# Whole fp32 matmuls in place of fp32r pairs in a recommendation tower, with thirteen held tables, four waits of GpSimd per turn, and a last turn in two tiles

## The edit

Held tables, one-hots and first layer's weights stay whole fp32, and each chunk or piece is one fp32 matmul; the high and low parts with their rounding and subtracting go, on ScalarE and VectorE. Thirteen tables are held in place of twelve. The one-hots have five buffers (four before), the rows and gram tiles have one buffer per tile of a turn (one for both before). VectorE now only compares, and ScalarE copies both halves of a gram. GpSimd waits within a turn at four places, before group 0 and 2 of either tile. In the last turn, tile 0 goes through the first and second layers (128 columns each) and then tile 1 does.

```diff
-NUM_HOT = 12
+NUM_HOT = 13
-    SLOTS = 4
+    SLOTS = 5
-        rows = sb("rows", [P, NR, D])
+        rows = [sb(f"rows{t}", [P, NR, D]) for t in range(2)]
-        gram = sb("gram", [P, NJ * P])
+        gram = [sb(f"gram{t}", [P, NJ * P]) for t in range(2)]
...
         def _(pool):
...
                         wait_rows_free(pool, s, t, g)
-                        if s > 0:
-                            wait_landed(s, t, g)
-                        if s > 0 and t == 0 and g == 1:
-                            pool.wait_ge(gram_done[1], 2 * s)
+                        if s > 0 and (t, g) == (0, 2):
+                            wait_gram(s - 1, 0)
+                        elif s > 0 and (t, g) == (1, 0):
+                            wait_gram(s - 1, 1)
+                        elif s > 0 and (t, g) == (1, 2):
+                            wait_landed(s, 1, 1)
+                        elif s > 0 and (t, g) == (0, 0):
+                            wait_landed(s - 1, 1, NG - 1)
...
         def _(dve):
-            turn(0, True, False)
-            with dve.Fori(1, TURNS - 1) as s:
-                turn(s, False, False)
-            turn(TURNS - 1, False, True)
-            rest_of_pairs(TURNS - 1)
+            for f in range(NH):
+                compare(0, f, True)
+            with dve.Fori(1, TURNS) as s:
+                for f in range(NH):
+                    compare(s, f, False)
...
         def _(act):
                     elif kind == "gram":
-                        copy_gram(act, copy, 0, s, *n, first)
+                        for h in range(2):
+                            copy_gram(act, copy, h, s, *n, first)
...
             def hot(s, u, first):
...
-                    for part in (hot_hi, hot_lo):
-                        if first:
-                            pe.wait_ge(hot_rounded if part is hot_hi else hot_split, f + 1)
-                        for c in range(HC):
-                            mm = nc.tensor.matmul(psum[:, bank, m * SB:(m + 1) * SB],
-                                                  part[0:HP_ROWS, f, c, :],
-                                                  onehot[f % SLOTS][0:HP_ROWS, c, :],
-                                                  start=(part is hot_hi and c == 0),
-                                                  stop=(part is hot_lo and c == HC - 1))
+                    for c in range(HC):
+                        mm = nc.tensor.matmul(psum[:, bank, (f % 2) * SB:(f % 2 + 1) * SB],
+                                              held[0:HP_ROWS, f, c, :], onehot[f % SLOTS][0:HP_ROWS, c, :],
+                                              start=(c == 0), stop=(c == HC - 1))
...
             def layer1_piece(o, c, n):
...
-                nc.tensor.matmul(o, w_hi, x_hi, start=(n == 0), stop=False)
-                nc.tensor.matmul(o, w_hi, x_lo, start=False, stop=False)
-                return nc.tensor.matmul(o, w_lo, x_hi, start=False, stop=(n == ZC))
+                return nc.tensor.matmul(o, w1_sb[0:rows_in, z, c * P:(c + 1) * P], x, start=(n == 0), stop=(n == ZC))
...
-            last_layer1(TURNS - 1)
-            layer2(TURNS - 1)
-            layer3(TURNS - 1)
+            begin_last(TURNS - 1)
+            for t in range(2):
+                last_layer1(TURNS - 1, t)
+                last_layer2(TURNS - 1, t)
+            last_layer3()
```

More of the change, by code:

```diff
@@ L3 @@
 from contextlib import ExitStack
-NUM_HOT = 12
+NUM_HOT = 13
 def dlrm_tower(nc, ids, dense, tables, ident, hot_ids, hot_tables, hot_rows, w1, b1, w2, b2, w3, out):
     fp32 = mybir.dt.float32
-    fp32r = mybir.dt.float32r
     i16 = mybir.dt.int16
@@ L30, in dlrm_tower @@
     HP_ROWS, HC = hot_rows.shape
-    SLOTS = 4
-    AHEAD = 4
+    SLOTS = 5
     N1, N2 = w1.shape[1], w2.shape[1]
@@ L36, in dlrm_tower @@
     ZC = len(FILL)
-    ZP = max(FILL)
     MOVED = 16 * len(PIECES)
     RELUS = C1 + C2
-    GROUPS = [list(range(g, min(g + 4, NR))) for g in range(0, NR, 4)]
+    ENDS = (0, 4, 7, 11, NR)
+    GROUPS = [list(range(a, b)) for a, b in zip(ENDS, ENDS[1:])]
     NG = len(GROUPS)
     IDS_A = SLOTS
-    HOT = [[f, f + 1] for f in range(0, NH - 2, 2)] + [[NH - 2], [NH - 1]]
+    HOT = [list(range(f, min(f + 2, NH))) for f in range(0, NH, 2)]
     assert NG == 4 and len(HOT) == 7 and C1 == 4 and C2 == 2
@@ L54, in dlrm_tower @@
     assert U % BANKS == 0
-    STEPS = (TILE0[:7] + [("round_pairs",)] + TILE0[7:] + [("layer", "1a"), ("gram", 0)] + TILE1[:1]
+    STEPS = (TILE0 + [("layer", "1a"), ("gram", 0)] + TILE1[:1]
              + [("layer", "1b")] + TILE1[1:3] + [("dense",)] + TILE1[3:] + [("layer", "2"), ("gram", 1), ("layer", "3")])
@@ L66, in sem @@
             return ctx.enter_context(nc.semaphore(name))
[L69 to L75, removed]
         idx = sb("idx", [P, TILES, NC], i32)
-        rows = sb("rows", [P, NR, D])
+        rows = [sb(f"rows{t}", [P, NR, D]) for t in range(2)]
         feats = sb("feats", [D, 2, P, NF])
-        dense_hi = sb("dense_hi", [D, SB], fp32r)
-        dense_lo = sb("dense_lo", [D, SB], fp32r)
-        gram = sb("gram", [P, NJ * P])
+        dense_sb = sb("dense_sb", [D, SB])
+        gram = [sb(f"gram{t}", [P, NJ * P]) for t in range(2)]
         pairs = sb("pairs", [P, ZC, SB])
-        pairs_lo = pairs[:, :, :].bitcast(fp32r)
-        pairs_hi = sb("pairs_hi", [P, ZC, SB], fp32r)
         h1 = sb("h1", [P, C1, SB])
@@ L90, in dlrm_tower @@
         ident_sb = sb("ident_sb", [P, P])
-        w1_hi = sb("w1_hi", [P, ZC + 1, N1], fp32r)
+        w1_sb = sb("w1_sb", [P, ZC + 1, N1])
         w2_sb = sb("w2_sb", [P, C1, N2])
@@ L95, in dlrm_tower @@
         b2_sb = sb("b2_sb", [P, C2])
-        hot_hi = sb("hot_hi", [P, NH, HC, D], fp32r)
-        onehot = [sb(f"onehot{n}", [P, HC, SB], fp32r) for n in range(SLOTS)]
+        held = sb("held", [P, NH, HC, D])
+        onehot = [sb(f"onehot{n}", [P, HC, SB]) for n in range(SLOTS)]
         hot_rows_sb = sb("hot_rows_sb", [P, HC])
         ids_b = sb("ids_b", [P, NH, SB], i16)
-        y = gram[64:65, 0:TURNS * SB]
+        y = gram[0][64:65, 0:TURNS * SB]
         psum = ctx.enter_context(nc.psum_tensor("psum", [P, 8, 512], fp32))
@@ L111, in dlrm_tower @@
         gathered = [[sem(f"gathered{t}_{g}") for g in range(NG)] for t in range(2)]
-        gathered_last = [[sem(f"gathered_last{t}_{g}") for g in range(NG)] for t in range(2)]
-        raw_in = [sem(f"raw_in{f}") for f in range(NH)]
+        held_in = [sem(f"held_in{f}") for f in range(NH)]
         ids_in = [sem(f"ids_in{n}") for n in range(2)]
@@ L117, in dlrm_tower @@
         weights_in = sem("weights_in")
[L118 to L127, removed]
+        w1_in = sem("w1_in")
+        dense_copied = sem("dense_copied")
         row_numbers = sem("row_numbers")
@@ L138, in dlrm_tower @@
         relu_out = sem("relu_out")
+        last_layer1_done = [sem(f"last_layer1_done{t}") for t in range(2)]
+        last_layer2_done = [sem(f"last_layer2_done{t}") for t in range(2)]
+        last_layer3_done = sem("last_layer3_done")
+        last_relu_out = sem("last_relu_out")
         y_out = sem("y_out")
@@ L157, in wait_rows_free @@
         def wait_rows_free(eng, s, t, g):
[L159 to L166, removed]
-        def copy_gram(eng, copy, h, s, t, first):
[L169 to L174, removed]
+            if s > 0:
+                wait_rows(eng, s - 1, t, g)
+        def copy_gram(eng, copy, h, s, t, first):
+            dst = gram[t][0:NJ, :].rearrange("i (j q h k) -> i j q h k", j=NJ, q=4, h=2)
+            if not first:
+                eng.wait_ge(pairs_in[t], MOVED * s)
             eng.wait_ge(gram_done[h], 2 * s + t + 1)
@@ L183, in move_pairs @@
                 eng.dma_start(pairs[p0:p0 + n * w, c, t * P:(t + 1) * P],
-                              gram[0:n, (j0 - 1) * P:(j0 - 1 + w) * P].rearrange(
+                              gram[t][0:n, (j0 - 1) * P:(j0 - 1 + w) * P].rearrange(
                                   "i (j b) -> i j b", j=w)).then_inc(pairs_in[t], 16)
@@ L201, in load_dense @@
                 wait_rows_free(sp, s, t, 0)
-                sp.dma_start(rows[:, 0, :], dense[2 * s + t, :, :]).then_inc(dense_in[t], 16)
+                sp.dma_start(rows[t][:, 0, :], dense[2 * s + t, :, :]).then_inc(dense_in[t], 16)
             def wait_gram(s, t):
-                if s == 0 and t == 0:
-                    sp.wait_ge(zeroed, 1)
-                elif t == 0:
+                if s > 0 and t == 0:
                     sp.wait_ge(mlp_b, 2 * s - 1)
@@ L215, in load_table @@
                 for a, b in ((0, 112), (112, HP_ROWS)):
-                    sp.dma_start(hot_raw[a:b, f, :, :], src[a:b, :, :]).then_inc(raw_in[f], 16)
+                    sp.dma_start(held[a:b, f, :, :], src[a:b, :, :]).then_inc(held_in[f], 16)
             sp.dma_start(hot_rows_sb[0:HP_ROWS, :], hot_rows).then_inc(hot_rows_in, 16)
@@ L229, in _ @@
                 load_table(f)
-            sp.dma_start(w1_raw, w1.rearrange("(c p) n -> p c n", p=P)).then_inc(raw_w1_in, 16)
```

(164 more changed lines are left out.)

## What the kernel has to compute

```
e = stack([tbl_f[ids[:, f]] for f in range(26)], axis=1)      # 2048 x 26 x 128, fp32
combined = concat([dense[:, None, :], e], axis=1)             # 27 features
z = einsum('bfd,bgd->bfg', combined, combined)[:, iu, ju]     # 351 pairs, upper triangle
h = concat([z, dense], axis=1)                                # 479
h = relu(h @ W_top1 + b_top1)                                 # 479 x 512
h = relu(h @ W_top2 + b_top2)                                 # 512 x 256
y = h @ W_top3                                                # 256 x 1
```

## The kernel as it stood

| | |
|---|---|
| time, median of 3 (lowest to highest) | 413.1 us (411.74 to 413.39) |
| the profiled execution: time, span | 414.71 us, 412.8 us |
| mean granted TensorE clock | 0.971 |
| PE busy | 354.5 us (86%) |
| DVE busy | 278.7 us (68%), of it 214.8 in 96 compares of 2282 ns |
| POOL busy | 222.2 us (54%), 224 gathers |
| ACT busy | 160.2 us (39%) |
| chain that ended last | PE 41%, DMA 19%, issue 14%, POOL 14%, DVE 8%, ACT 2% |

### Its profile

One profiled execution on the slowest core, in us unless ns is written; L12 is line 12 of the kernel. 1 busy time (PEld: TensorE's weight loads), 2 busy tenths in 40 slices (PEclk: granted clock), 3 DMA queues, 4 the chain that ended last, 5 costly groups with the idle time before them and its releaser, 6 DMA issues.

```text
span 412.8 us, 14516 instructions
## 1 busy us (share of the span) xinstructions
PE 354.5 (86%) x6416; PEld 330.3 (80%) x6416; DVE 278.7 (68%) x190; ACT 160.2 (39%) x271; POOL 222.2 (54%) x228
## 2 busy tenths in 40 slices
PE   0777768997988989899897989899997989998836
PEld 0767658996978988899797978899797989997635
DVE  2999697982669656992798376973799186932200
ACT  2356352343333453334433253334523353346302
POOL 5777423666247664666356664666465754665000
PEclk9999968998899999999999999999999999999979
DMA  7999313311133113311222113311331123211000
GB/s 171 263 251 281 96 27 101 94 47 44 45 98 89 38 49 103 95 44 44 89 75 71 44 55 102 91 46 44 100 87 52 44 59 98 59 44 50 14 18 2
DMA packets 22607, 33.30 MB, mean 81 GB/s; under 512 B 6111, under 2 KB 14943, under 8 KB 22587
## 3 DMA queue, kind: packets, MB, share of 16 engines
q1 hardware_dynamic: 15234, 18.26, 16.1%
q0 software_dynamic: 7168, 14.69, 13.7%
q10 hardware_dynamic: 186, 0.09, 0.1%
HBM read 29.93 MB, written 0.01 MB: 73 GB/s over the span
## 4 chain that ended last, share of the span: by engine, by line
PE 41%; DMA 19%; issue 14%; POOL 14%; DVE 8%; ACT 2%; SPq 1%; POOLq 0%; ACTq 0%; DVEq 0%
DMA rows<-table,idx 17%; POOL rows L272 14%; PE psum L478 14%; PE psum L504 9%; PE psum L561 7%; DVE onehot L297 4%; PE psum L493 3%; PE psum L517 3%; DVE hot_lo L284 3%; PE psum L518 3%; PE psum L519 2%; DMA lows<-table 2%; ACT feats L356 1%; SPq L183 1%; DMA pairs<-gram 1%
## 5 line engine op out<-in xcount | busy, mean ns | idle before, releaser
L272 POOL DMA_INDIRECT rows<-table,idx x224 | 222.0, 991 | 156.9 <-issue 64.7
L297 DVE TENSOR_TENSOR onehot<-ids_b,psum 125x2048 fp32r<-125x2048 int16 x96 | 214.8, 2282 | 14.8 <-PE psum L478 7.7
L356 ACT ACTIVATE feats<-psum 128x512 f32<-128x512 f32 (+2 forms) x120 | 81.2, 707 | 133.5 <-PE psum L478 106.2
L478 PE MATMUL psum<-onehot,hot_hi 125*128 125x256 f32 x768 | 111.0, 287 | 18.1 <-ACT hot_hi L356 10.5
L478 PEld LDWEIGHTS psum<-onehot,hot_hi 125*128 125x128 f32 x768 | 98.3, 191 | 22.7 <-issue 14.4
L478 PE MATMUL psum<-onehot,hot_lo 125*128 125x256 f32 x768 | 107.7, 283 | 0.0
L478 PEld LDWEIGHTS psum<-onehot,hot_lo 125*128 125x128 f32 x768 | 98.5, 190 | 1.0
L280 DVE COPY gram<-psum 26x416 f32<-26x416 f32 x64 | 37.4, 584 | 87.1 <-PE psum L504 84.3
L504 PE MATMUL psum<-feats 128*26 128x26 f32 x4096 | 48.0, 194 | 11.7 <-issue 8.2
L504 PEld LDWEIGHTS psum<-feats 128*26 128x26 f32 x4096 | 42.7, 105 | 19.1 <-issue 14.2
L493 PE MATMUL psum<-ident_sb,rows 128*128 128x128 f32 x240 | 38.3, 289 | 17.1 <-DMA rows<-table,idx 8.5
(11 more groups left out here) (24 smaller groups left out, 126.1 us busy)
## 6 DMA issues: line engine op xcount, KB each, us to landing
lows<-table SPq DMA_DIRECT2D x12, 448.0 KB
ids_b<-hot_ids SPq DMA_DIRECT2D x8, 512.0 KB
rows<-table,idx POOLq DMA_INDIRECT x224, 2.5
ids_b<-hot_ids SPq DMA_DIRECT2D x8, 256.0 KB, 3.6
rows<-dense SPq DMA_DIRECT2D x16, 64.0 KB, 1.9
lows<-w SPq DMA_DIRECT2D x1, 1024.0 KB, 25.4
lows<-table SPq DMA_DIRECT2D x12, 52.0 KB
pairs<-gram SPq DMA_DIRECT2D x16, 39.0 KB
```

Source lines behind the costliest of these rows:

```text
L272: pool.indirect_dma_start(out=rows[:, f, :], out_offset=None, in_=tables[f - 1], in_offset=bass.IndirectOffsetOnAxis(ap=idx[:, 2 * s + t, ...
L297: nc.vector.tensor_tensor(onehot[f % SLOTS][0:HP_ROWS, :, :], ids_b[0:HP_ROWS, f:f + 1, :].to_broadcast([HP_ROWS, HC, SB]), psum[0:HP_ROWS ...
L356: return nc.scalar.activation(o, x, ACT.Copy)
L478: mm = nc.tensor.matmul(psum[:, bank, m * SB:(m + 1) * SB], part[0:HP_ROWS, f, c, :], onehot[f % SLOTS][0:HP_ROWS, c, :], start=(part is h ...
```

## Measured

Slower: a run takes 36.5% more time than it did.

The changed kernel takes 562.62 us (561.41 to 566.03), the kernel before 412.67 us (411.32 to 414.12): 1.365 times as long, 95% interval 1.361 to 1.368. That is 149.9 us more; the prediction was 560 us.

What follows compares the result with a forecast made beforehand. TensorE, busy for 86% of the span, was taken to set the turn; seven turns at +21.7 us give +152 us, the first turn ends nearly the same, the tail gives -4: 413 + 152 - 4 = 561. Predicted 560 us, 8 in 10 between 546 and 577.

Steps and rivals of the forecast that it cites:

- the step that carries the result: Held tables on TensorE: a whole fp32 matmul costs 0.43 us, so a table goes from 1.89 to 3.46 us.
- The other outcome that the prediction weighed: Second layer: fp32 matmul with one-hot operand at the pair's price, 0.236 us a chunk; about 405 us; faster, chance 0.02.
- The turn: TensorE's turn: held tables +22.3 us, first layer +1.2, transposes -0.3, waits -1.5; +21.7 us, +152 for seven turns.
- 1.5 us of TensorE's waits: Of some 3 us of TensorE's waits a turn, 1.5 us vanish as compares and gathers hide under about 67 us.
- the 1.2 forecast: First layer of a turn: from 48 x 0.118 = 5.7 us to 16 x 0.43 = 6.9 us, +1.2 us.
- The first turn: First turn: TensorE's 45 us replace VectorE's compare and subtraction as the pace, with nearly the same end.
- The thirteenth table: Held tables of a turn: 12 x 1.89 = 22.7 to 13 x 3.46 = 45.0 us; two transposes fewer give back 0.3.
- The tail: Kernel's end: loses rounding, subtraction and tile 0's first two layers, but ScalarE copies both gram halves; about -4 us.
- 1.8 us for the rounding and subtracting that go: Tail: the rounding and the subtraction fall away, 1.8 us, part of the tail's about -4 us.

## Looking back

### Why the prediction was right, and which of its terms were off

**The main cause is the price of a matmul on the engine that bounds the kernel.** A whole fp32 matmul of 256 columns takes 0.43 us, the two fp32r matmuls that it replaces 0.24 us, and TensorE has 832 of them (13 tables x 8 chunks x 8 turns). With nothing but this price put back in the changed kernel (each chunk as two fp32r matmuls, the low part left out) the time falls from 562.6 to 411.1 us, no more than the 412.9 us of the kernel before. With nothing but whole fp32 for the twelve held tables put into the kernel before, the time rises to 534.1 us. The prediction had this from the kernel's own trace, since the second layer was whole fp32 already: sixteen records in 3.46 us. It is the step that carries the result, and it held within 0.02 us a table. The other outcome that the prediction weighed, about 405 us if a whole fp32 matmul ran at the pair's price, is excluded by the changed kernel's trace: four tables take 13.92 us there, and 7.70 with the pair's price put back.

The Trainium skill, "FP8 and Floating Point Precision", section "TensorE Precision Notes", says that true FP32 is four passes through the array. Estimated from that page, with one column a cycle taken for a pass at 2.4 GHz, 256 columns are 4 x 256 / 2.4 = 427 ns; the trace agrees, with 3.46 us for eight, 433 ns each.

**The turn: right in kind, 1.6 us too long.** The prediction said +21.7 us a turn and 152 us for seven; measured were +20.1 us in the steady turns and 142.4 us in seven. Two terms make most of the difference. It let 1.5 us of TensorE's waits vanish; in the steady turns nearly all did, 2.5 us down to 0.2, which is 0.8 us. And it took the gram matrices to be unchanged, where the first tile's went from 3.3 to 2.3 us and the second's from 2.7 to 3.3 (means of the steady turns), 0.5 us in all. The first layer in whole fp32 cost 1.05 us a turn (6.94 against 5.89), near the 1.2 forecast. The waits went for more than one reason. The prediction's was that gathers and compares hide under a longer turn, and in the kernel before with only its held tables made whole fp32 no wait is left. But with the changed kernel's order and the old price they are 0.2 us as well, in a turn of only 45.45 us.

**The first turn: the step that missed.** The prediction took it that VectorE's compare and subtraction paced the first turn and that TensorE's 45 us would end at nearly the same time. The held tables took 39 us there before (10.5 to 49.6 us), so 45 us was already 6 more, by the trace before; and 49.3 us is what they took (9.4 to 58.7): the 45 us, 1.8 us for the transposes between them, and 2.3 us because the first four tables ran in 16.3 us in place of 14.0, at a granted clock of 1.00, at the start of the kernel; why isn't shown. The second turn's held tables began 9.7 us later, where the forecast put nothing. This miss and the one in the turn have opposite signs, 9.7 against 9.6 us, so that the total came out closer (spans +147.2, forecast +148) than its terms. That closeness is luck.

**The thirteenth table costs; it doesn't save.** With twelve tables in the changed kernel the time is 539.1 us, 23.6 us less. Each held table puts 3.46 us a turn on the bound engine and takes two transposes of 0.11 us from it; the two gathers that it saves belong to GpSimd, which waited anyway. The turn is 2.5 us longer for it and not 3.2, as the second tile's gram matrices took 4.03 us on average with twelve tables and 3.27 with thirteen. So the way from 412.9 to 562.6 us has three parts: to 534.1 with twelve tables whole fp32, to 539.1 with the rest of the change (whole fp32 in the first layer, buffers, order, divided last turn), to 562.6 with the thirteenth table.

**The tail: the size was near (4 us less forecast, 4.9 found), the reasons were not.** The prediction counted 1.8 us for the rounding and subtracting that go. With the last turn undivided, but without those two steps, the tail is as long as before: 25.7 us from the first copy out of the last gram matrices to the end, against 24.9. ScalarE's eight copies in a row took 4.3 us (540.0 to 544.2 us), where VectorE and ScalarE side by side took 2.4 for four each (387.9 to 390.4 us), and that gave the 1.8 us back; the first layer, in whole fp32, took 7.1 us against 6.4. The whole gain is the divided last turn's: undivided, the kernel takes 568.1 us, 5.4 more. It hides tile 0's layers under tile 1's transfer, and TensorE comes to tile 1's layers without a wait: undivided, TensorE stands 2.4 us for the pairs, and the first layer then runs at a granted clock of 0.61 for 3.7 us, between the levels 1.2 and 2.4 GHz, and takes 7.1 us in place of 5.2. The kernel before had the same: 0.51 from 398.5 to 403.3 us, with fp32r matmuls 0.21 us apart there and 0.12 us behind it.

The Trainium skill, "TensorE: Matmul & The Clock Gate", section "HAM oscillation — how this bites in real kernels", tells of matmuls that start cold after each wait for a DMA; the granted clock of 0.61 behind the wait of 2.41 us for the pairs agrees, and so does the 0.51 behind the 6.80 us in which the kernel before waited for the pairs' transfer, rounding and subtraction.

**What stays open.** The four stops of GpSimd, the fifth one-hot buffer, the two row buffers and ScalarE's gram copies weren't tried apart. With the fp32r price back the turn is 45.45 us against 45.57, but TensorE has about 2.7 us more to do in it (1.9 for the thirteenth table, 1.05 for the first layer, less 0.2 for two transposes), while its waits are 0.2 in place of 2.5 us and its gram matrices take 0.4 us less. So at the old price the rest of the change pays for that work; which part of it does isn't shown. Under whole fp32 there was nothing left to win: the longer turn alone had taken the waits away, and the rest of the change, its first layer included, made the twelve-table kernel 5.0 us slower. Open too is the pace of the gram matrices, which moved by up to 1.3 us a tile between these kernels for the same work.

### What to carry to other kernels

Look for the new operation already at work somewhere in the old trace: the price of a whole fp32 matmul stood in the second layer's records, and record counts would have hidden it. On a bound engine multiply that price out and let its waits vanish first; when another engine paced a stretch, compare the new work with that stretch's real length. Where a transfer must be waited for at the end, giving TensorE half of the work in the meantime saves that half, and here the slow restart of the other half as well. A change of schedule that pays at one price of the bound engine's work can be worth nothing at another: see first whether waits are left.

### What the runs showed of the hardware that was not expected

The same wait of 2.7 us in the last turn was followed by different clocks. In the changed kernel TensorE stood for 2.73 us and went on at 1.00. With the last turn undivided it stood for 2.73 us and went on at 0.54, then stood for 2.41 us and went on at 0.61, which cost the first layer 1.9 us. With the last turn divided and the held tables at the fp32r price it stood for 2.72 us and went on at 0.50. In all three TensorE had been busy for at least 99% of the 10 us before. What decides isn't shown; tile 1's layers, which follow tile 0's without a gap, were at 1.00 in both divided tails. The gram matrices of one tile, 256 records of the same shape, took 2.36, 3.16, 3.50 and 4.39 us at places with a full clock, some of them broken by "issue". And a comparison that writes its one-hot as fp32 takes as long on VectorE as one that writes fp32r, 2287 and 2282 ns.
